# Matmuls of zeros in more of TensorE's waits, in every local layer of an eight-core attention kernel

### What does this kernel compute?

```python
x = L0_attn_x                                    # 1 x 2048 x 128
h = layernorm(x) * (1 + ca) + sa
x = x + ga * causal_attention(h)                 # 16 heads of 64, over all 2048 tokens
h = layernorm(x) * (1 + cb) + sb
y = h
for i in range(6):                               # the local layers
    q, k, v = split(y @ Wqkv[i]); q, k = l2norm(q) * qs, l2norm(k) * ks   # 16 heads of 64
    q, k = rotary with position-dependent scale
    y = y + attention in windows of 32 (own window and the one before) @ Wo[i]
    y = y + (a * gelu(gate)) @ W2[i] + b2        # a, gate = layernorm(y) @ W1[i] + b1, 341 wide each
x = x + gb * y
```

### What was edited?

- In `layers_steps`, where the first half of a `turn` is the last thing TensorE did ahead of the second half, a new step `idle` is put between them: ten matmuls of 128 columns of zeros, behind a wait for the side bank to be free. There are 8 such places.
- `keep_busy` gets a number for the layers 0 to 4: six of 192 columns ahead of `output` where g = 1, six ahead of `mean`, seven ahead of `variance`. In layer 5 mean and variance have eight and nine instead of six and seven, and the output of part 0 has six.
- The entry: 36 instead of 18 ahead of the variance, 66 instead of 50 ahead of the first projection, 56 instead of 45 ahead of the first scores, 30 ahead of the second tile of phase 1 and 16 instead of 8 ahead of the third and fourth; all of 128 columns.
- The first projection of a layer's part has 18 instead of 14 ahead of it, the scores of phase 22 have 48 instead of 45.
- Layer 4, part 1: 36 of 128 columns ahead of the first `gate` and 36 ahead of `down`.

No other engine's instructions change.

```diff
--- before.py
+++ after.py
@@ -884,6 +884,9 @@
             *([("gate", l, s, m)] for m in range(len(HID_TILES))), [("gelu", l, s)], [("product", l, s)], [], [("down", l, s)]]
 
 
+PE_KINDS = ("project", "squares", "values", "scores", "turn", "weigh", "output", "mean", "variance", "gate", "down")
+
+
 def layers_steps():
 
 
@@ -894,6 +897,8 @@
 
     def turn(half):
         nonlocal turned
+        if half and [step[0] for step in steps if step[0] in PE_KINDS][-1] == "turn":
+            steps.append(("idle", turned))
         steps.append(("turn", turned, half))
         turned += half
 
@@ -1291,10 +1296,10 @@
 
         @block.tensor
         def _(pe):
-            def keep_busy(l, bank, times):
-
-                if l == DEPTH - 1:
-                    for _ in range(times):
+            def keep_busy(l, bank, times, before=0):
+
+                if l is not None:
+                    for _ in range(times if l == DEPTH - 1 else before):
                         nc.tensor.matmul(bank, identb2[:], filler[:, 0:bank.shape[1]], start=True, stop=True)
 
             def fill(bank, times):
@@ -1312,12 +1317,12 @@
                     c0, cols = tile_cols(p, i)
                     use = n["pair"]
                     quad = (QUADS * g + i // 2) * P
-                    if p == 1 and i >= 2:
-                        fill(turned_bank[:, 0:P], 8)
+                    if p == 1 and i:
+                        fill(turned_bank[:, 0:P], 30 if i == 1 else 16)
                     wait_pair_free(pe, use)
                     if i == 0:
                         if p == 0 or l and g == 0:
-                            fill(pair_bank(use)[:, 0:P], 50 if p == 0 else 14)
+                            fill(pair_bank(use)[:, 0:P], 66 if p == 0 else 18)
                         if p == 0:
                             pe.wait_ge(tables_in, 16 * TABLE_DMAS)
                         pe.wait_ge(xa_ready, x_count(l, s))
@@ -1355,7 +1360,7 @@
                         pe.wait_ge(lowered, j)
                     if k == 0:
                         if p in (0, len(PHASES) - 2):
-                            fill(score_banks[:, 0, 0:P] if p else turned_bank[:, 0:P], 45)
+                            fill(score_banks[:, 0, 0:P] if p else turned_bank[:, 0:P], 48 if p else 56)
                         pe.wait_ge(rescaled, tile_no(p, TILES))
                     banks = score_banks.rearrange("p r (d b k) -> p r b d k", d=QUADS, b=2)
                     for r in range(2):
@@ -1374,6 +1379,9 @@
                                     if b == 0 and d == QUADS - 1 and f == 1:
                                         mm.then_inc(half_scored, 1)
                     mm.then_inc(scores_full, 1)
+                elif kind == "idle":
+                    wait_free(pe, side_free, n["side"])
+                    fill(side(n["side"])[:, 0:P], 10)
                 elif kind == "turn":
                     j, f = args
                     _, queries, keys = block_cols(j)
@@ -1405,8 +1413,8 @@
                     cols = places(l, s)[1]
                     last = max(j for j, item in enumerate(ITEMS2) if item[0] == p)
                     wait_free(pe, side_free, n["side"])
-                    if p == len(PHASES) - 1:
-                        keep_busy(l, side(n["side"])[:, 0:2 * BQ], 8)
+                    if g:
+                        keep_busy(l, side(n["side"])[:, 0:2 * BQ], 8 if p == len(PHASES) - 1 else 6, 6)
                     pe.wait_ge(aoT_ready, last + 1 + 1)
                     for c in range(4):
                         mm = nc.tensor.matmul(side(n["side"])[:, 0:cols], wo[:, l % 2, 4 * g + c, :], aoT[:, g, c, 0:cols],
@@ -1416,7 +1424,7 @@
                     l, s = args
                     c0, w = places(l, s)
                     wait_free(pe, side_free, n["side"])
-                    keep_busy(l, side(n["side"])[:, 0:2 * BQ], 6)
+                    keep_busy(l, side(n["side"])[:, 0:2 * BQ], 8, 6)
                     if l is None:
                         fill(turned_bank[:, 0:P], 2)
                     else:
@@ -1426,9 +1434,9 @@
                 elif kind == "variance":
                     w = places(*args)[1]
                     wait_free(pe, side_free, n["side"])
-                    keep_busy(args[0], side(n["side"])[:, 0:2 * BQ], 7)
+                    keep_busy(args[0], side(n["side"])[:, 0:2 * BQ], 9, 7)
                     if args[0] is None:
-                        fill(turned_bank[:, 0:P], 18)
+                        fill(turned_bank[:, 0:P], 36)
                     pe.wait_ge(csquare_ready, n["ln"] + 1)
                     nc.tensor.matmul(side(n["side"])[:, 0:w], means[:], csquare[:, 0:w], start=True, stop=True).then_inc(side_full, 1)
                 elif kind == "gate":
@@ -1438,7 +1446,7 @@
                     wait_pair_free(pe, use)
                     if m == 0:
                         keep_busy(l, ps[:, 0 if w > HALF_BANK else use % 2, 0:2 * BQ], 14)
-                        if l == DEPTH - 1 and s == 0:
+                        if (l, s) in ((DEPTH - 1, 0), (DEPTH - 2, 1)):
                             fill(pair_bank(use)[:, 0:P], 36)
                         pe.wait_ge(xn_ready, n["ln"] + 1)
                         wait_weights(pe, ffn_in, FF_DMAS, l)
@@ -1451,8 +1459,8 @@
                     w = places(l, s)[1]
                     wait_free(pe, side_free, n["side"])
                     keep_busy(l, side(n["side"])[:, 0:2 * BQ], 14)
-                    if l == DEPTH - 1:
-                        fill(side(n["side"])[:, 0:P], 36 if s == 0 else 16)
+                    if l == DEPTH - 1 or (l, s) == (DEPTH - 2, 1):
+                        fill(side(n["side"])[:, 0:P], 16 if (l, s) == (DEPTH - 1, 1) else 36)
                     pe.wait_ge(hidden_ready, n["gelu"])
                     for m, (f0, rows) in enumerate(HID_TILES):
                         mm = nc.tensor.matmul(side(n["side"])[:, 0:w], w2[0:rows, l % 2, m, :], hidden[0:rows, m, 0:w],
```

### What did one profiled run look like?

How to read it: one execution, slowest core, us unless ns; L and a number is a source line. 1 busy time by engine, 2 the same in 40 slices (tenths; PEclk the granted TensorE clock), 3 DMA queues, 4 the chain that set the end, 5 groups by cost and what they waited for, 6 DMA issues and landing times. The chain is left out here.

```text
span 1144.2 us, 18797 instructions; the slowest of 8 cores (1115.6 to 1144.2 us)
## 1 busy us (share of the span) xinstructions
PE 1004.0 (88%) x6730; PEld 677.8 (59%) x6730; DVE 772.3 (67%) x1132; ACT 521.7 (46%) x984; POOL 473.3 (41%) x406
## 2 busy tenths in 40 slices
PE   6769889988998899987898999899998999997996
PEld 3445445544654455545666767576776776775875
DVE  2756785677577757646763878477886886864663
ACT  3423434443444344443542656264655565553542
POOL 2213763377337734655432344243533533531310
PEclk9999999999999899999975989598998999986898
DMA  6165125313531353316000004000400500400000
GB/s 205 29 146 113 28 71 119 69 28 72 109 70 29 74 106 79 66 23 138 1 1 1 1 1 94 1 1 1 94 2 1 93 2 4 91 2 0 1 2 5
DMA packets 79499, 56.34 MB, mean 49 GB/s; under 512 B 56976, under 2 KB 66478, under 8 KB 76974
## 3 DMA queue, kind: packets, MB, share of 16 engines
q1 hardware_dynamic: 79024, 54.62, 22.4%
q10 hardware_dynamic: 384, 0.52, 0.2%
HBM read 23.53 MB, written 0.13 MB: 21 GB/s over the span
## 5 line engine op out<-in xcount | busy, mean ns | idle before, releaser
L460 ACT ACTIVATE pt<-ps 128x460 f32<-128x460 f32 (+3 forms) x256 | 129.7, 521 | 212.9 <-PE ps L610 136.4
L381 POOL TENSOR_TENSOR keysum<-pt,keysum 128x460 f32<-128x460 f32 (+3 forms) x148 | 166.3, 1124 | 119.0 <-ACT pt L460 109.5
L754 DVE TENSOR_REDUCE mpart<-ps 128x1 f32<-128x1024 f32 (+3 forms) x128 | 140.1, 1116 | 77.1 <-PE ps L582 70.1
L1208 POOL TENSOR_TENSOR probs<-probs,rden_l 96x1024 f32<-96x1024 f32 (+5 forms) x50 | 87.7, 1754 | 241.9 <-DVE rden_l L1535 241.8
L1199 POOL TENSOR_TENSOR rot<-parts 128x384 f32<-128x384 f32 (+6 forms) x96 | 101.6, 1062 | 136.8 <-DVE parts L1504 136.2
L609 PE MATMUL ps<-qx,kx 128*128 128x460 f32 (+3 forms) x256 | 114.9, 449 | 18.5 <-ACT qm L478 10.6
L1371 PE MATMUL ps<-qk 32*96 32x128 f32 (+5 forms) x1600 | 118.5, 294 | 4.6
L1371 PEld LDWEIGHTS ps<-qk 32*96 32x96 f32 (+5 forms) x1600 | 95.3, 168 | 36.4 <-issue 20.3
L628 PE MATMUL ps<-pt,vv 128*64 128x460 f32 (+3 forms) x512 | 112.7, 552 | 0.0
L582 PE MATMUL ps<-kx,qx 128*128 128x512 f32 (+3 forms) x256 | 87.3, 422 | 13.8 <-DMA qm<-shared_c 4.5
L1251 ACT ACTIVATE vb<-ps 128x512 f32<-128x512 f32 (+5 forms) x50 | 29.8, 597 | 148.2 <-PE ps L1345 148.0
(11 more groups left out here) (160 smaller groups left out, 1802.8 us busy)
## 6 DMA issues: line engine op xcount, KB each, us to landing
kx<-shared_a SPq DMA_DIRECT2D x24, 256.0 KB, 3.1
kx<-shared_b SPq DMA_DIRECT2D x24, 256.0 KB, 3.4
km<-shared_a SPq DMA_DIRECT2D x24, 256.0 KB, 4.0
shared_a<-in_Wqkv SPq DMA_DIRECT2D x24, 256.0 KB, 5.8
qx<-shared_c SPq DMA_DIRECT2D x64, 64.0 KB, 2.8
wv_l<-in_Wqkv SPq DMA_DIRECT2D x6, 512.0 KB, 5.9
wo_l<-in_Wo SPq DMA_DIRECT2D x6, 512.0 KB, 5.9
qm<-shared_c SPq DMA_DIRECT2D x32, 64.0 KB, 3.0
```

The lines of the kernel that those rows point to most:

```text
L381: nc.gpsimd.tensor_tensor(out, new, old, ALU.mult if first else ALU.add).then_inc(summed[False], 1)
L460: nc.scalar.activation(pt[:, (KB * n + kb) % PT_BUFFERS, q], score_bank(x)[:, q], ACT.Exp, scale=DH ** -0.5).then_inc(pt_ready, 1)
L754: nc.vector.tensor_reduce(mpart[:, h % 2, i, k:k + 1], slot(n)[:, 0:k1 - k0], AX.X, ALU.max)\
L1208: nc.gpsimd.tensor_tensor(buf, buf, rden[0:queries, j % 2, :].unsqueeze(2) .to_broadcast([queries, HEADS_AT_ONCE, keys]), ALU.mult).then_i ...
```

### What were the times without the change?

| | |
|---|---|
| time, median of 3 runs | 1144.61 us (1138.9 to 1243.01) |
| the profiled execution | 1146.01 us |
| its span, slowest core (core 1) | 1144.2 us |
| spans of the eight cores | 1115.6 to 1144.2 us |
| TensorE busy (matmul), core 1 | 1004.0 us, 88% |
| VectorE, ScalarE, GpSimd busy | 772.3, 521.7, 473.3 us |

### What did the forecast say?

It took TensorE's clock, lost behind short waits, as the bound; terms of -25.7 and +1.4 us sum to -24.3 on core 5, a 1116.9 us span, giving a forecast of 1118 us, range 1104 to 1139.

### Faster or slower?

Faster: a run takes 2.7% less time than it did.

The changed kernel takes 1110.61 us, the median of four executions (1108.91 to 1113.65). The kernel before, on the same chip, takes 1141.52 us. The ratio is 0.9731, with a 95% interval of 0.969 to 0.9771. Executions in which the cores of a die were slowed by a lower clock than the other die's are left out of every median and ratio here.

The account below looks back on a forecast made before the run.

Parts of the forecast that it names:

- Rival D: Zeros don't hold the clock: it falls as before and only 1.4 us is added, 1146 us; chance 0.06.
- (a): Layer 0 part 0: zeros in phase 1 and the entry close waits that end in a fall, -4.3 us.
- (b): Layer 0 part 1 group 0: ten zeros between transposes should hold the clock on any core, -9.1 us.
- Rival A: Ten zeros between bare transposes are too few, so the falls behind those waits stay, 1136 us; chance 0.20.
- (c): Layer 1 part 1: part-filled transpose wait, clock back sooner, -3.4 us, between -1.3 and -5.6.
- (d): Layer 3 part 0 group 1: 3.4 us of lost clock comes back at 0.85 each, -2.9 us.
- (e): Layer 4 part 0 group 1: the lost clock comes back, -1.6 us.
- (f): Layer 4 part 1's feed-forward, in layer 5 part 0 group 1: -4.4 us, the middle between 0 and 8.7.
- (g): Window 1000.36 to 1036.73: clock lost in projections that get no zeros, so 0 us won.
- The cost: Added zeros that don't fit their waits in four spots, plus 0.5 us for spots at 1.2 GHz: +1.4 us.
- Rival C: Zeros outrun their waits where the clock has already fallen, nothing is won back, 1158 us; chance 0.04.
- Rival B: No fall any more behind the entry, -36.7 us of lost clock on core 5, 1106 us; chance 0.15.

Follow-up runs that it names:

- The last kernel of the study: The changed kernel with sized zeros between five items' transposes, 100 overlong layer 5 zeros removed, zeros added at phase 21, item 47 and a layer 5 mean; 1091.47 us.

### Why was the prediction right, and where its terms were off?

**The mechanism.** The lost time was the clock, and the clock was lost behind short waits. Both hold: with zeros at output, mean and variance, layer 3 part 0 group 1 is 23.37 us at 1.00, without them 26.43 us at 0.87, with all other zeros in place. Waits of 0.67 to 0.76 us between short pieces cost 3 us there. The Trainium skill, "TensorE: Matmul & The Clock Gate", section "Why this matters for your kernels", tells to avoid gaps several times longer than these; by it no zeros in these waits would have moved the stage, so the rule and the measurement differ here, and the measurement decides. Rival D, in which the clock falls as before and only the cost is added (1146 us), is refuted by this pair of runs. Whether transposes hold the clock less well than other matmuls do, which the prediction took up, no run here shows.

**(a)** -4.3 forecast, -4.2 measured; the fall in item 1 stayed, as said, and 34 zeros instead of ten remove it. No run takes out the zeros of the entry and of phase 1 by themselves. But the twelve profiles that have them show 34.4 us at 1.00 for layer 0 part 0 group 0 on all 96 cores, and of the 16 cores without them eight have 35.1 to 37.8 us.

**(b)** -9.1 forecast, -9.3 measured. The reason given was too strong: "should hold it on any core" fails on 7 of 48 cores. Rival A, that ten zeros are too few, was half true: true for items 1 and 15, true now and then for item 5.

**(c)** -3.4 forecast, -2.4 measured. The upper end stood for a fall that vanishes between the transposes of item 15. It did not vanish, and 32 zeros remove it for another 3.1 us; the measured -2.4 is in the lower half of the range. It isn't won by the ten zeros either, since the stage is as long without them.

**(d)**, **(e)** -2.9 and -1.6 forecast, -3.1 and -1.5 measured. Term (e) was read from two cores of which one had the fall and one had not, (d) from the lost clock of a single fall. The cause of (d) is shown; for (e) it isn't, as four cores keep 22.8 us with the zeros at output, mean and variance taken out.

**(f)** -4.4 forecast, -6.4 measured. This is the largest miss: the middle was taken between 0 and 8.7 because the rows didn't tell waits from clock. The runs do. With only the zeros between transposes the stage is 28.3 us on core 5, with all the zeros of the change 25.7: 3.8 and 2.6 us. The 2.6 us belong to those at gate and down, as the stage is still 25.8 us without the ones at output, mean and variance.

**(g)** 0 forecast, -0.7 measured; the fall stayed on all cores. It was left because it gets no zeros, and twenty of them removed it.

**The cost** was put at +1.4 us; no stage that ran at 1.00 in both kernels grew by more than 0.2 us, and five became 0.2 us shorter, so the net on core 5 is about -0.6. The two that grew, layer 4 part 1 group 0 and layer 5 part 1 group 0 (0.20 and 0.16 us), hold the variances of layers 4 and 5, part 0, for which the prediction had +0.25 and +0.17. Those two terms were right; what it didn't foresee are the stages that became shorter. The sum for core 5 was -24.3, measured -27.6 with the cost in it, and -28.2 with all other stages of the layers. Rival C's mechanism exists, as the run with doubled zeros shows (0.6 to 1.0 us where such a half-layer begins), but with six, six and seven zeros it costs 0.2 us at two places.

**The slowest core.** The prediction took one core as its ledger and let it stay the slowest. Core 5 gained a further 12.9 us ahead of the layers and in the entry by chance, and core 3 became the slowest, with 3.2 us in a fall of the last stage that no term had (51.4 us against 48.2). The forecast span was 1116.9 us, the measured one 1107.1. Of these 9.8 us, 3.9 are the terms (core 5 without its luck would stand at 1141.2 - 28.2 = 1113.0), and 5.9 are how starts and entries fell on the cores. That luck worked against the forecast's number; the width of the range covered it. Rival B (nothing falls any more, 1106 us) was not the kernel after, which still falls in items 1 and 15, at phase 21 and on some cores at item 49. The last kernel of the study comes near to it: behind the entry and ahead of its last microseconds one core of eight falls once (3.4 us).

### What carries over to other kernels?

Look for lost clock before looking for long waits: cut windows at the same program step on several cores, and a stage that is 26.8 us at 0.55 on one core and 17.7 us at 1.00 on another names its own price. Then fill the waits just ahead of each fall, with as many zeros as the wait holds and no more: length of the wait over the length of one zero. After that measure again, because the families of zeros don't add up one by one (those between transposes alone brought 0.5%, all together 2.7%), and check that older zeros don't still run when their data is there.

### What did the runs show of the hardware?

**The piece behind a filled wait starts sooner.** In stages at a clock of 1.00 in both kernels, layer 2 part 0 group 0 went from 18.7 to 18.5 us and layer 4 part 0 group 0 from 16.8 to 16.6 us, and the mean and variance above start 0.05 and 0.07 us sooner. Layer 2 part 0 group 0 is 18.7 us again without the zeros at output, mean and variance, and 18.5 us without those between transposes. So the former made these stages faster with no clock to win.

**A fall outlasts the wait by far.** In the kernel after, the clock falls behind the third projections of phase 21, and the scores and values behind them run at 1.2 GHz with no wait between them. That is why one wait of 1.15 us cost 3.7 us.

**The entry takes 16.1 or 20 to 22 us, without a cause that is shown**, in every kernel. In the slow case VectorE's write of xa (L1572) takes 4.31 us instead of 1.60, and the multiplication ahead of it (L1568) 1.20 instead of 0.66. Core 3 and then core 5 of the kernel after:

```profile
514.10 1.20 DVE L1568 TENSOR_TENSOR center<-center,rstd_l 128x480 f32<-128x480 f32 x1 [3.19 <-ACT rstd_l L1288]
515.33 4.31 DVE L1572 TENSOR_SCALAR xa<-center,gates 64x480 f32<-64x480 f32 x2
```

```profile
517.42 0.66 DVE L1568 TENSOR_TENSOR center<-center,rstd_l 128x480 f32<-128x480 f32 x1 [3.19 <-ACT rstd_l L1288]
518.12 1.60 DVE L1572 TENSOR_SCALAR xa<-center,gates 64x480 f32<-64x480 f32 x2
```

GpSimd works beside VectorE meanwhile. In the slow case its eight table writes (L1179) take 5.75 us instead of 6.02, and its cast of the masks (L1190, 3.17 us in both) starts 0.88 us after the write of xa begins instead of 1.69, so that the two overlap. All 112 cores of the fourteen profiles are of one kind or the other, 42 slow and 70 fast, with these lengths to 0.03 us. The cast isn't what starts the slow case: L1568 is slow before the cast begins, beside the same table writes as in the fast case. What decides between the two is not shown, and no run was made on it.
